# A rewritten preamble in a gated cross-attention block with a two-term fp16 feed-forward network

**Trace summary.** The page is one execution under the profiler, slowest core; times in us unless marked ns, Lnnn a source line. Parts: engine busy times, 40 slices in busy tenths (PEclk is TensorE's granted clock), DMA queues, the critical chain, the costliest instruction groups (busy, mean ns, idle before and its releaser), DMA issues.

```text
span 217.2 us, 3237 instructions
## 1 busy us (share of the span) xinstructions
PE 205.4 (95%) x1279; PEld 136.7 (63%) x1279; DVE 115.6 (53%) x375; ACT 75.9 (35%) x171; POOL 19.7 (9%) x22
## 2 busy tenths in 40 slices
PE   7494889999999999999999999999999999999994
PEld 3484639889998884755445956555447844444473
DVE  0549989377747747934561549619433374121231
ACT  2155178342662326551421235631322072121110
POOL 7079910000000000000000000000000000000000
PEclk9658599999999999999999999999999999999999
DMA  6995000100000006000000032000000020000002
GB/s 165 314 400 232 2 3 5 48 0 0 3 0 2 3 0 193 3 0 0 0 0 3 0 106 92 0 0 0 0 3 0 0 97 3 0 0 0 0 27 72
DMA packets 4334, 9.64 MB, mean 44 GB/s; under 512 B 561, under 2 KB 1232, under 8 KB 4320
## 3 DMA queue, kind: packets, MB, share of 16 engines
q1 hardware_dynamic: 4176, 9.33, 12.2%
q0 software_dynamic: 144, 0.10, 0.3%
HBM read 7.34 MB, written 2.10 MB: 43 GB/s over the span
## 4 chain that ended last, share of the span: by engine, by line
PE 88%; DVE 6%; DMA 3%; issue 1%; SPq 1%; ACT 0%; DVEq 0%
PE hid L684 51%; PE hid L662 13%; PE aux L704 10%; PE hid L704 3%; PE aux L619 3%; DMA wvT_sb<-wvT 3%; PE hid L712 3%; PE aux L635 3%; DVE out_gate L569 2%; PE aux L644 2%; PE aux L628 1%; DVE gate_x L583 1%; DVE out_gate L573 0%; DVE out_gate L580 0%; DVE row_scale L446 0%
## 5 line engine op out<-in xcount | busy, mean ns | idle before, releaser
L484 DVE SCALAR_TENSOR_TENSOR h_lo<-hid,h_hi 128x512 f16<-128x512 f32 (+1 forms) x80 | 46.6, 584 | 69.8 <-ACT h_hi L307 69.6
L307 ACT ACTIVATE h_hi<-hid 128x512 f16<-128x512 f32 (+1 forms) x80 | 40.8, 510 | 104.4 <-PE hid L684 77.9
L684 PE MATMUL hid<-h_hi,W 128*128 128x512 f16 (+1 forms) x320 | 66.0, 336 | 0.0
L684 PE MATMUL hid<-h_lo,W 128*128 128x512 f16 (+1 forms) x320 | 61.9, 336 | 0.0
L684 PEld LDWEIGHTS hid<-h_lo,W 128*128 128x128 f16 x320 | 31.4, 98 | 23.6
L684 PEld LDWEIGHTS hid<-h_hi,W 128*128 128x128 f16 x320 | 32.4, 101 | 21.9
L662 PE MATMUL hid<-nT_hi,W 128*128 128x512 f16 (+1 forms) x80 | 20.4, 336 | 0.3 <-ACT nT_hi L297 0.3
L662 PE MATMUL hid<-nT_lo,W 128*128 128x512 f16 (+1 forms) x80 | 20.4, 337 | 0.3 <-DVE nT_lo L473 0.3
L704 PE MATMUL aux<-W,h_hi 128*128 128x256 f16 x96 | 12.4, 273 | 0.0
L704 PE MATMUL aux<-W,h_lo 128*128 128x256 f16 x96 | 12.4, 273 | 0.0
L635 PE MATMUL aux<-V,probsT 77*128 77x256 f32 x32 | 8.8, 416 | 3.8 <-DVE V L557 3.8
(11 more groups left out here) (99 smaller groups left out, 176.7 us busy)
## 6 DMA issues: line engine op xcount, KB each, us to landing
xT_sb<-xT SPq DMA_DIRECT2D x8, 256.0 KB, 4.0
k_sb<-k SPq DMA_DIRECT2D x3, 512.0 KB, 8.5
x_sb<-x SPq DMA_DIRECT2D x3, 512.0 KB, 10.5
out<-x_sb SPq DMA_DIRECT2D x3, 512.0 KB, 3.0
x_sb<-x SPq DMA_DIRECT2D x2, 256.0 KB, 7.5
out<-x_sb SPq DMA_DIRECT2D x4, 128.0 KB, 1.9
wkT_sb<-wkT SPq DMA_DIRECT2D x1, 256.0 KB, 2.7
wq_sb<-wq SPq DMA_DIRECT2D x1, 256.0 KB, 3.7
```

The source lines that it names most:

```text
L307: nc.scalar.activation(h[:, n % KH, tokens], hid[n % NF][:, 0:width], ACT.Relu).then_inc(hi_done, 1)
L484: V.scalar_tensor_tensor(lo[:, n % KH, tokens], hid[n % NF][:, 0:width], 0.0, hi[:, n % KH, tokens], ALU.max, ALU.subtract).then_inc(lo_do ...
L684: last = nc.tensor.matmul(hid[m % NF][:, 0:width], W1[:, k, m * P:(m + 1) * P], h1[i][:, k, tokens], start=(k == 0 and i == 0), stop=(k == ...
```

**Old kernel.**

- time, median of 3 runs: 220.94 us (220.75 to 221.38)
- time of the profiled execution: 219.04 us
- its span: 217.2 us
- TensorE busy: 205.4 us (95%)
- VectorE busy: 115.6 us (53%)
- ScalarE busy: 75.9 us (35%)
- GpSimd busy: 19.7 us (9%)
- TensorE's share of the chain that ended last: 88%

**Task.**

```python
q = layernorm(x) @ Wq.T + bq
k, v = split(ctx @ Wk.T + bk)                     # 77 keys, 256 wide, per batch
attn = softmax(where(mask, -inf, q @ k.T))
x = x + tanh(g_xattn) * ((attn @ v) @ Wfc.T + bfc)
h = concat([n, -n]) with n = layernorm(x)
h = relu(s0 * (h @ sign(k0))) * 2                 # 512 -> 1024
h = relu(s1 * (h @ sign(k1))) * 2                 # 1024 -> 1024
x = x + tanh(g_ffn) * s2 * (h @ sign(k2))         # 1024 -> 256
```

**Patch.** The loads are reordered, with the query weights first; the two small vectors come in one load on SyncE's queue; all of xT gets a place of its own in SBUF. K, G, the bias product and V are taken for both batches in one product each (154 columns). The first half chunk uses a PSUM bank per tile. The scores of half 1 and of chunk 1 are taken in the preamble. The small gate arithmetic goes from VectorE to GpSimd. W0 becomes one subtraction of bytes on VectorE, in four parts, and the scale goes into the split of the normalised rows. GpSimd starts W1 only once the first half's normalised rows are there; W1 is kept in two halves of columns, and three pieces of the first are made by ScalarE. The root is exp(-0.5 ln(var + eps)), followed by a Newton step; for the second normalisation this step goes into the scale of the output. The second layer of part 0 goes through its first four column groups with the inner index outermost. Inside `mlp` the threaded work is put at other groups.

```diff
@@ SyncE: loads @@
+            sp.dma_start(wq_sb[:], wq).then_inc(wq_in, 16)
             sp.dma_start(ctxT_sb[:], ctxT).then_inc(ctx_in, 16)
             sp.dma_start(wkT_sb[:], wkT).then_inc(wk_in, 16)
-            sp.dma_start(wq_sb[:], wq).then_inc(wq_in, 16)
+            sp.dma_start(small_sb[:], small).then_inc(small_in, 16)
+            sp.dma_start(xT_sb[:, 0, 0], xT[:, 0, 0]).then_inc(xT_in[0], 16)
+            sp.dma_start(x_sb[:, 0, span([0])], x_rows[:, 0, span([0])]).then_inc(x_in[0], 16)
             sp.dma_start(wvT_sb[:], wvT).then_inc(wv_in, 16)
...
@@ GpSimd @@
+            n = then(nc.gpsimd.tensor_tensor(out_gate[:, 0:1], signs[:, 3, 0:1], signs[:, 3, 1:2], ALU.mult))
...
+            pool.wait_ge(xn_done[0], TB)
+            for i in range(2):
+                pool.wait_ge(k1_in[i], 16)
+                for k in range(KH):
+                    if (i, k) in [(0, piece) for piece in ACT_PIECES]:
+                        continue
+                    nc.gpsimd.tensor_scalar(W1[:, i, k], k1_sb[:, i, k], weight_scale[:, 1:2],
+                                            weight_scale[:, 2:3], ALU.mult, ALU.add).then_inc(W1_done, 1)
             pool.wait_ge(k2_in, 16)
             nc.gpsimd.tensor_scalar(W2[:], k2_sb[:], 2.0, -1.0, ALU.mult, ALU.add).then_inc(W2_done, 1)
@@ VectorE: threaded work in mlp @@
-                    if halves and part is None and n == 5:
-                        variance(next_c, query_rows(next_c, halves))
                     if halves and n == 7:
...
+                        variance(queries, next_c, halves)
                         softmax_max(next_c, halves)
-                    if halves and n == 10:
-                        residual(next_c, halves)
-                    if halves and n == 12:
+                    if halves and n == {0: 9, 1: 12, None: 11}[part]:
+                        residual(next_c, halves, value_scale(next_c, halves))
+                    if halves and n == (12 if part == 0 else 13):
                         normalise(next_c, halves)
@@ VectorE: normalise, and the preamble from the scores on @@
+            def newton_step(r, c, halves):
+                s, n = span(halves), unit_count(c, halves)
+                dve.wait_ge(r.aggregated, n)
+                V.tensor_scalar(r.var_eps[:, s], r.mean_var[:, s, 1], EPS, None, ALU.add)
+                dve.wait_ge(r.guess_done, n)
+                n = then(V.tensor_tensor(r.newton[:, 0, s], r.guess[:, s], r.guess[:, s], ALU.mult))
+                dve.wait_ge(dve_step, n)
+                return then(V.scalar_tensor_tensor(r.newton[:, 1, s], r.newton[:, 0, s], -0.5, r.var_eps[:, s],
+                                                   ALU.mult, ALU.mult))
...
+                        V.tensor_scalar(xn[:, t], x_sb[:, c, t], norms.mean_var[:, t, 0:1], norms.guess[:, t:t + 1],
                                         ALU.subtract, ALU.mult).then_inc(xn_done[h], 1)
+                n = newton_step(norms, c, halves)
+                dve.wait_ge(out_gate_done, 1)
+                dve.wait_ge(dve_step, n)
+                then(V.tensor_scalar(out_scale[:, c, s], norms.newton[:, 1, s], 1.5, out_gate[:, 2:3],
+                                     ALU.add, ALU.mult))
...
+            def subtract_W0(k, i):
+                part = slice(i * H // 2, (i + 1) * H // 2)
+                V.tensor_tensor(W0[:, k, part], k0_sb[:, k, part], k0_sb[:, KD + k, part],
+                                ALU.subtract).then_inc(W0_done, 1)
...
             softmax_max(0, [0])
             dve.wait_ge(bfc_in, 16)
             evacuate_V2(0)
+            scale_step = value_scale(0, [0])
+            dve.wait_ge(k0_in, 16)
+            subtract_W0(0, 0)
+            residual(0, [0], scale_step)
+            evacuate_V2(1)
             normalise(0, [0])
+            subtract_W0(1, 0)
+            dve.wait_ge(weight_scale_done, 1)
+            for k in range(KD):
+                dve.wait_ge(first_hi_done, k + 1)
+                V.scalar_tensor_tensor(nT[1][:, k, 0:HALF], ps_first_nT[k], weight_scale[:, 0:1],
+                                       nT[0][:, k, 0:HALF], ALU.mult, ALU.subtract).then_inc(first_lo_done, 1)
+            subtract_W0(0, 1)
+            subtract_W0(1, 1)
             mlp(0, 0, 0, [1])
@@ TensorE: mlp, second layer @@
+                if part == 0:
+                    for k in range(KH):
+                        if k == 6:
+                            transpose_probs(next_c, halves)
+                        if k == 7:
+                            attend_values(next_c, halves)
...
+                        for m in range(NF):
+                            if k == 0:
+                                pe.wait_ge(lo_done, before + KH + m - NF + 1)
+                            for i, ready in enumerate((hi_done, lo_done)):
+                                if m == 0:
+                                    pe.wait_ge(ready, before + k + 1)
+                                last = second_layer(m, k, i)
...
+                    if halves and part != 0 and m == (4 if part == 1 else 3):
                         transpose_probs(next_c, halves)
+                    if halves and part != 0 and m == (5 if part == 1 else 4):
                         attend_values(next_c, halves)
@@ TensorE: preamble @@
-            project_K(0)
+            for m in range(KD):
+                product(ps_K[m], lambda k: wkT_sb[:, k, m * P:(m + 1) * P],
+                        lambda k: ctxT_sb[:, k]).then_inc(K_mm, 1)
+            for k in range(KD):
+                pe.wait_ge(wqc_done, k + 1)
+                pe.wait_ge(KT_done, k + 1)
+                for m in range(KD):
+                    part = nc.tensor.matmul(ps_G[m], wqc[:, k, m * P:(m + 1) * P], KT[:, k],
+                                            start=(k == 0), stop=(k == KD - 1))
...
             attend_values(0, [0])
-            pe.wait_ge(G_done, CB)
-            fold_keys(1)
-            keep_busy(4, hid[0])
...
+            score_half(0, 1)
+            fold_values(1)
+            pe.wait_ge(xT_in[1], 16)
+            for h in both:
+                for i, t in enumerate(tiles_of(h)):
+                    for k in range(KD):
+                        last = query_score(ps_early[:, t], 1, h, i, k)
+            last.then_inc(early_mm, 1)
+            pe.wait_ge(xn_done[0], TB)
...
             mlp(0, 0, 0, [1])
```

More of the change, by code:

```diff
@@ L1 @@
 from contextlib import ExitStack
+from itertools import count
 import numpy as np
@@ L30, with flamingo_kernel @@
 EPS = 1e-5
[L31 to L38, removed]
+HUGE = 3e38
+LN_EXP = "natural_log_exp_and_others"
+def flamingo_kernel(nc, x, xT, ctxT, wkT, wvT, wq, wfcT, small, bfc, mask, k0, k1, k2, out):
     f32, f16, u8, i32 = mybir.dt.float32, mybir.dt.float16, mybir.dt.uint8, mybir.dt.int32
@@ L172, in flamingo_kernel, with span, unit_count @@
         both = range(HALVES)
+        units = [(0, [0]), (0, [1])] + [(c, both) for c in range(1, NC)]
+        ACT_PIECES = (5, 6, 7)
         def tiles_of(h):
             return range(h * TB, (h + 1) * TB)
-        def span(h):
-            return slice(h * TB, (h + 1) * TB)
+        def span(halves):
+            return slice(halves[0] * TB, (halves[-1] + 1) * TB)
+        def unit_count(c, halves):
+            return 1 if (c, halves) == (0, [0]) else c + 2
         def groups_before(c, part):
@@ L206, in _ @@
+            sp.dma_start(x_sb[:, 0, span([1])], x_rows[:, 0, span([1])]).then_inc(x_in_second, 16)
             sp.dma_start(k2_sb[:], k2).then_inc(k2_in, 16)
-            for c in range(1, NC):
+            sp.dma_start(x_sb[:, 1], x_rows[:, 1]).then_inc(x_in[1], 16)
+            for c in range(2, NC):
                 sp.dma_start(x_sb[:, c], x_rows[:, c]).then_inc(x_in[c], 16)
[L210 to L215, removed]
@@ L232, in _, with then @@
         def _(pool):
-            pool.dma_start(cols[:], bias_cols).then_inc(cols_in, 16)
-            pool.dma_start(scal[:], scalars.partition_broadcast(P)).then_inc(scal_in, 16)
+            step = count(1)
+            def then(instruction):
+                instruction.then_inc(pool_step, 1)
+                return next(step)
             pool.dma_start(mask_sb[:], mask.partition_broadcast(P)).then_inc(mask_in, 16)
@@ L257, in _ @@
[L257 to L261, removed]
+            nc.gpsimd.tensor_scalar(signs[:, 0], scal[:, 2:4], 0.0, 0.0, ALU.is_lt, ALU.add)
+            n = then(nc.gpsimd.tensor_scalar(signs[:, 1], scal[:, 2:4], 0.0, 0.0, ALU.is_gt, ALU.add))
@@ L304, in mlp @@
                 for n in range(HB):
-                    h = (h1, h2)[n // KH][0]
+                    hi = (h1, h2)[n // KH][0]
                     act.wait_ge(hidden_mm, groups_before(c, part) + n + 1)
-                    nc.scalar.activation(h[:, n % KH, tokens], hid[n % NF][:, 0:width], ACT.Relu).then_inc(hi_done, 1)
-                    if halves and part != 1 and n == 6:
-                        root_queries(next_c, halves)
```

(188 more changed lines are left out.)

474 lines of the change are left out of this document (170 added, 304 removed).

**After the run.** The kernel now needs 4.3% less time.

The kernel after takes 211.09 us (median of 4 runs, 210.63 to 211.28) against 220.84 us before: a ratio of 0.9573, with a 95% interval of 0.9506 to 0.964. The span of the profiled execution fell from 217.2 to 209.5 us, by 7.7 us (211.25 us against 219.04 us by its own time); the executions of before that were not profiled are mostly slower than its profiled one.

The account below looks back on a forecast made before the run. TensorE was taken as busy without a break from the first network product on, so gains come ahead of that or by removing products: -12.2 + 6 = -6.2 us, giving 214.7 us, 210.5 to 218 in 8 of 10 cases.

Parts of the forecast that it names:

- The first network product: End of the preamble: first network products should start near 23 us instead of 32.
- The standstill's size: Preamble: VectorE seems to stand still while GpSimd builds W0 and W1, the value product waiting behind it; 7 us won.
- The load order: Preamble: the new order takes TensorE's 3.06 us wait for the value weights out of the chain; about 3 us won.
- Score products out of the stream: Twelve score products (0.18 us each) move from TensorE's stream into the preamble; 2.2 us won.
- these gaps: TensorE waits where four column groups end together, 1 us, and at part 1's last transposition, 1 us; both given back.
- What is given back: Losses from packed products, VectorE's standstill beside W1, column groups ending together and part 1's later attention; together 6 us.
- a standstill of VectorE behind the normalised rows: W1 beside Newton step, W0 and low parts: about 0.6 us some seven times, partly hidden; 3 us given back.
- the products packed between the attention and the transposition: First half: these products may outlast the gap before the transposition; 1 us given back.
- The way to a slower kernel: Standstill doubles (6 us), second layer waits for W1 (4), lower clock (4 more), load order wins nothing: about 223 us; slower 0.05.

**Why the prediction was right in the main and its sum too small.**

**Direction and cause: right.** The prediction was 214.7 us, in a range of 210.5 to 218; 211.09 us lies inside it, near its lower edge. Its largest term was that VectorE stands still while GpSimd builds the network's weights. That is the main cause of the outcome: put into the old kernel alone, the gate arithmetic on GpSimd ahead of W0 brings 220.70 to 215.18 us, and the same with W1 held back until the first normalised rows brings 211.79 us, 8.9 of the 9.75 us that the whole change brings. Taking only that hold out of the new kernel costs 4.0 us; in its trace 1.6 us of that arise because TensorE, kept waiting behind VectorE's parts of W0, went on at a granted clock of 0.53. In the profiled executions the end of the first scores hardly moved (14.63 to 14.82 us), and neither did the time from the first network product to the end (185.60 to 185.36 us); the stage between them fell from 16.97 to 9.32 us. The first network product came at 24.14 us, where about 23 was forecast. The Trainium skill, "SBUF — State Buffer", section "Who interferes with whom", states that VectorE and GpSimd share a pair of ports to SBUF as an exclusive lock, so that a VectorE instruction with two SBUF inputs waits for a whole GpSimd instruction that reads SBUF, and that issue order decides who waits. This case agrees: an operation on 128x1 elements took 3.89 us beside a GpSimd addition of 4.05 us, ending at 19.98 us and 19.96 us.

**The standstill's size: too small.** It was put at 7 us; the two parts alone, the gate arithmetic moved and W1 held back, brought 8.9 us. VectorE's timeline of the old kernel has more held operations than the two that the forecast rested on (3.89 and 1.06 us):

```profile
21.26 1.07 DVE L576 TENSOR_TENSOR all_masked<-all_masked 128x2 f32<-128x2 f32 x1
...
22.59 0.94 DVE L580 TENSOR_TENSOR out_gate<-out_gate,gates 128x1 f32<-128x1 f32 x1
23.45 1.32 DVE L583 TENSOR_TENSOR gate_x<-all_masked,gates 128x1 f32<-128x1 f32 x4
...
25.01 0.90 DVE L446 TENSOR_SCALAR row_scale<-row_scale,gate_x 128x2 f32<-128x2 f32 x1
```

With the two that the forecast had, these six rows took 9.2 us; at the times of such operations that nothing held up (0.16 us, 0.33 for a group of four, 0.23 for the scale) it would be 1.2 us. That makes about 8 us of standstill, an estimate. The rest can be the own time of the twelve small operations that left this stretch, about 1.9 us at 0.16 us each, also an estimate; it was not run by itself. The steps that only hold W1 back (3.4 us in the old kernel, 4.0 in the new) contain no such part. TensorE's idle 3.8 us before the first products of the values with the probabilities, and its granted clock of 0.50 from 22 to 26 us, the lower of its two levels (1.2 GHz), lay beside this row: those products ended at 24.80 us, the scale of the rows that the chain went on with at 25.91 us.

**The load order: wrong.** The prediction took 3 us off for the wait for the value weights. In its place came a wait of 4.37 us for the key weights, now third in the queue; they landed at 9.02 us, and the first scores ended 0.2 us later than before, although their eight products took 0.98 instead of 1.72 us, at a granted clock of 1.00 instead of 0.50. With the query weights put back behind the key weights the new kernel takes 209.47 us: this order does not bring 3 us, and by the medians it costs 1.6, though the intervals of the two kernels overlap. The step that failed was to take one wait off the chain without asking which load would end the next one. The forecast put the key products behind the wait for the value weights, but in the old kernel the first of them had run ahead of it, from 4.28 us; with the key weights moved back one place, these products became what the chain waited for. Why they landed so late another run shows: with the mask and the bias, which GpSimd copies to many partitions, sent later, they landed 3.4 us after their issue instead of 7.4.

**Score products out of the stream: right, and hidden by gaps.** The twelve products moved into the preamble were put at 2.2 us. The time from the first network product on shrank by only 0.24 us, so about 2 us came back in it: the gap ahead of 26.75 us in which TensorE waits for the first low part, shorter ones up to 37.7 us where four groups end together, and 0.3 us at the transposition in part 1, whose eight products took 1.18 us instead of 0.87. The forecast had 2 us for these gaps, among the terms given back, so for this stage its sum (-0.2 us) was right.

**What is given back: too large.** It was put at 6 us: the 2 us of gaps above, 3 for a standstill of VectorE behind the normalised rows, and 1 for the products packed between the attention and the transposition. The standstill hardly reached the chain. The Newton step and the scale behind it lost about 0.25 us (0.48 us against 0.23 us later on, with GpSimd idle), and the four parts of W0 took about 0.65 us each as they did alone. GpSimd was the one that waited: its 13 pieces of W1 took 0.77 us as a rule and up to 1.84 us. Who came first held the other up, and VectorE's work came in a row. Later, from 30.51 to 32.74 us, three operations of the next Newton step did stand still (0.75, 0.63 and 0.72 us instead of about 0.16), but TensorE had products meanwhile. With that hold taken out, and so GpSimd's work let in earlier, the same parts of W0 met its last, longer piece, and two of them took 2.94 us instead of 1.28.

```profile
L286 POOL TENSOR_SCALAR W<-k_sb,weight_scale x13: 768/773/1841, 22.8 to 33.5; 128x512 f16<-128x512 uint8 x13
```

These are the 13 pieces in the new kernel (shortest, median and longest in ns). The packed products were to cost 1 us; the transposition behind them began 0.3 us after the normalised rows.

**The sum: close in part by luck.** 3 us were counted for a load order that brought nothing, and some 4 us were taken off for a standstill and packed products that cost about half a microsecond; the two errors nearly cancel. What is left is mostly the standstill, which was put too low. The way to a slower kernel was added up wrongly: its four items (standstill doubled, the second layer waiting for W1, the lower clock, no gain from the load order), put on 214.7 us, come to about 229 us and not 223. Of them only the load order came; in the profiled execution TensorE waited for no piece of W1, and its granted clock read 1.00.

**What stays open.** The rest of the change (both batches in one product, a bank per tile, W0 on VectorE, the moved scores, the new root, the order of the products in the first two layers) was not run alone. What it brings in sum, with the cost of the load order in it, is the difference between a ratio of 0.9573 and one of 0.9605, and the two intervals overlap. The loads also land up to 1.8 us earlier or later from one execution to the next with the same order (the wait for the value weights ended at 8.36 us in the old kernel, at 7.11 us with the gate arithmetic moved, and at 8.88 us with W1 held back too), which no run here explains.

**What to carry to other kernels.**

Before a preamble's chain is rearranged, look for operations on a handful of elements that last microseconds, and lay them beside the other engine's timeline: if both end together, one waits for the other, and moving a few small operations or one start time can bring most of a large rewrite (here 8.9 of 9.75 us). The order of two starts can hang on hundredths of a microsecond: in one execution an operation that began 0.01 us behind GpSimd's addition took 4.08 us instead of 0.49. And a standstill can cost twice, where TensorE waits behind it and goes on at its lower clock. Long GpSimd operations on SBUF belong where VectorE has nothing on the chain, and when they must meet, in short pieces behind VectorE's own run. A load put first pays only if what it feeds ends the wait; read from the trace which load the chain goes on with, and what each earlier load does to its landing.

**What the runs showed of the hardware that was not expected.**

The same product takes two durations at the same granted clock in the record. The key products (128x154, fp32) in the kernel after, behind 4.37 us without a product, and in the run with the broadcast loads later, behind 0.4 us, each in the answer on their weights (shortest, median, longest in ns):

```profile
L716 PE MATMUL hid<-ctxT_sb,wkT_sb x8: 462/464/596, 9.2 to 11.1; 128*128 128x154 f32 x8
```

```profile
L716 PE MATMUL hid<-ctxT_sb,wkT_sb x8: 292/294/590, 5.2 to 6.4; 128*128 128x154 f32 x8
```

The granted clock of both stretches reads 1.00, so there the column does not tell the slower products; the durations of one form do. What made them slower is not shown. In the kernel before, the column does show a slow stretch behind a pause of 3.06 us: 0.50 from 8 to 17 us.

Small loads copied to many partitions held up large ones: with the mask and the bias copied to the partitions from the start, the loads moved 23 GB/s between 4 and 5 us with the DMA engines 69% busy, and the key weights took 7.4 us to land; with these two loads sent later the rate there was 255 GB/s and the landing took 3.4 us.
